# A state-space kernel that takes every row of B by broadcast DMA instead of from TensorE

**Profile.** How to read it: one execution, slowest core, us unless ns; L and a number is a source line. 1 busy time by engine, 2 the same in 40 slices (tenths; PEclk the granted TensorE clock), 3 DMA queues, 4 the chain that set the end, 5 groups by cost and what they waited for, 6 DMA issues and landing times. The chain is left out here.

```text
span 3937.0 us, 37599 instructions
## 1 busy us (share of the span) xinstructions
PE 3301.8 (84%) x8972; PEld 1458.0 (37%) x8972; DVE 3467.9 (88%) x2562; ACT 2316.7 (59%) x3458; POOL 3344.6 (85%) x1514
## 2 busy tenths in 40 slices
PE   3899989899989889899889898999998889964580
PEld 1333333333333333333333333333333333324580
DVE  1999999999999999999999999999999999993235
ACT  2666666666666666666666666666666666621230
POOL 0999999999999999999999999999999999973207
PEclk8999999999999999999999999999999999985795
DMA  6332333333333333333333233333233333320222
GB/s 187 104 103 92 102 101 101 103 104 102 98 101 103 102 102 98 95 105 108 102 101 100 93 102 103 102 104 102 92 100 101 100 103 101 97 89 24 60 62 80
DMA packets 241047, 386.75 MB, mean 98 GB/s; under 512 B 25376, under 2 KB 69792, under 8 KB 240448
## 3 DMA queue, kind: packets, MB, share of 16 engines
q1 hardware_dynamic: 236736, 375.98, 31.3%
q0 software_dynamic: 4096, 8.40, 0.7%
HBM read 362.26 MB, written 22.02 MB: 98 GB/s over the span
## 5 line engine op out<-in xcount | busy, mean ns | idle before, releaser
L1099 POOL TENSOR_TENSOR ch<-h_state,c_bcast 128x1024 f32<-128x1024 f32 x1024 | 2462.4, 2421 | 239.0 <-DVE h_state L899 235.6
L899 DVE TENSOR_TENSOR_SCAN h_state<-ps_decays,dbu 128x1024 f32<-128x1024 f32 x1024 | 2315.8, 2276 | 76.3 <-ACT ps_decays L738 76.3
L503 PE MATMUL ps_sum<-ch,ident_sb 128*128 128x512 f32 x4096 | 1924.9, 597 | 20.7 <-DVE gated L871 20.0
L738 ACT ACTIVATE ps_decays<-delta,a_sb 128x510 f32<-128x510 f32 x2048 | 1322.1, 679 | 934.8 <-DVE h_state L899 932.7
L503 PEld LDWEIGHTS ps_sum<-ch,ident_sb 128*128 128x128 f32 x4096 | 764.7, 191 | 851.1 <-issue 819.6
L888 DVE TENSOR_TENSOR dbu<-du,ps 128x1024 f32<-128x1024 f32 x768 | 921.0, 1199 | 33.3 <-PE ps L495 30.9
L1109 POOL TENSOR_TENSOR dbu<-du,b_bcast 128x1024 f32<-128x1024 f32 x256 | 602.5, 2353 | 0.1
L495 PE MATMUL ps<-bc_parts,sel_sb 96*128 96x512 bf16 x768 | 296.3, 386 | 273.0 <-DVE dbu L888 271.9
L432 PE MATMUL ps<-layer_in,w_tap_sb 128*128 128x512 f32 (+3 forms) x1024 | 482.8, 594 | 3.0 <-ACT sp_relu L720 1.4
L432 PEld LDWEIGHTS ps<-layer_in,w_tap_sb 128*128 128x128 f32 x1024 | 195.5, 191 | 250.7 <-issue 248.9
L495 PEld LDWEIGHTS ps<-bc_parts,sel_sb 96*128 96x128 bf16 x768 | 74.2, 97 | 566.7 <-DVE dbu L888 401.1
(11 more groups left out here) (110 smaller groups left out, 2046.7 us busy)
## 6 DMA issues: line engine op xcount, KB each, us to landing
c_bcast<-bc_hbm SPq DMA_DIRECT2D x1024, 256.0 KB, 3.2
b_bcast<-bc_hbm SPq DMA_DIRECT2D x256, 256.0 KB, 3.7
sorted_x<-zero_rows SPq DMA_DIRECT2D x1, 4608.0 KB, 33.8
u<-sorted_x SPq DMA_DIRECT2D x18, 256.0 KB, 2.9
sorted_y<-u SPq DMA_DIRECT2D x18, 256.0 KB, 2.4
x_stage<-in_x SPq DMA_DIRECT2D x16, 256.0 KB, 4.0
bc_hbm<-dt_rows SPq DMA_DIRECT2D x64, 64.0 KB, 2.9
out<-z_gate SPq DMA_DIRECT2D x16, 256.0 KB, 2.4
```

What stands on the lines that cost most here:

```text
L503: last = pe.matmul(ps_y[h], ident_sb[:, :], ch[:, n % RING, h, :], start=(n == 0), stop=(n == D_STATE - 1))
L738: act.activation(ps_decays[:, n % 2, h * T:(h + 1) * T].rearrange("p (s t) -> p s t", s=SPT)[:, :, 1:SEQ], delta[:, k % 2, h, :].rearrange ...
L899: dve.tensor_tensor_scan(h_state[:, n % RING, :], ps_decays[:, n % 2, :], dbu[:, n % RING, :], 0.0, ALU.mult, ALU.add).then_inc(scanned, 1)
L1099: pool.tensor_tensor(ch[:, n % RING], h_state[:, n % RING, :].rearrange("p (h t) -> p h t", h=HALVES), c_bcast[:, n % C_RING, :].unsqueeze ...
```

**Old kernel.**

| what | value |
|---|---|
| median of 3 runs | 3940.07 us (3937.69 to 3942.11) |
| profiled execution, its own time | 3938.79 us |
| its span in the trace | 3937.0 us |
| VectorE busy | 3467.9 us (88%) |
| GpSimd busy | 3344.6 us (85%) |
| TensorE busy | 3301.8 us (84%) |
| ScalarE busy | 2316.7 us (59%) |
| mean rate of DMA | 98 GB/s |

**Computes.**

```python
x_dbl = jnp.einsum('bld,ed->ble', u, wx)
dt = x_dbl[..., :DT_RANK]
Bm = x_dbl[..., DT_RANK:DT_RANK + D_STATE]      # D_STATE = 16
Cm = x_dbl[..., DT_RANK + D_STATE:]
delta = jax.nn.softplus(jnp.einsum('blr,dr->bld', dt, wdt) + bdt)
dA = jnp.exp(jnp.einsum('bld,dn->bldn', delta, A))
dBu = jnp.einsum('bld,bln->bldn', delta * u, Bm)
def step(h, inp):
    dA_t, dBu_t, C_t = inp
    h = dA_t * h + dBu_t
    y = jnp.einsum('bdn,bn->bd', h, C_t)
    return (h, y)
```

**Patch.** B is no longer split in three parts, and TensorE neither subtracts the parts nor broadcasts rows. All sixteen rows of B of a step are loaded from HBM by broadcast DMA into a ring of four rows in SBUF, in index order, and both VectorE and GpSimd read their products' B from it. The loads of B are woven with those of C in SyncE's one queue. The selection and subtraction matrices and their two loads are gone, ScalarE makes two copies a step of the projection instead of five, and the router's logits keep the PSUM bank that the broadcasts had.

```diff
+B_RING = 4
-        b_bcast = sb("b_bcast", [P, len(ON_POOL), T])
+        b_bcast = sb("b_bcast", [P, B_RING, T])
...
-            def load_b(s, k, i):
-                wait(sp, pool_dbu_ready, (s - 1) * len(ON_POOL) + i + 1)
-                sp.dma_start(b_bcast[:, i, :], bc_hbm.ap()[k % 2, ON_POOL[i]:ON_POOL[i] + 1, :].to_broadcast([P, T])
-                             ).then_inc(b_loaded[i], 16)
+            def load_b(s, k, n):
+                before_s, before_n = (s, n - B_RING) if n >= B_RING else (s - 1, n - B_RING + D_STATE)
+                if before_n in ON_POOL:
+                    wait(sp, pool_dbu_ready, before_s * len(ON_POOL) + ON_POOL.index(before_n) + 1)
+                else:
+                    wait(sp, dbu_ready, before_s * len(ON_DVE) + ON_DVE.index(before_n) + 1)
+                sp.dma_start(b_bcast[:, n % B_RING, :], bc_hbm.ap()[k % 2, n:n + 1, :].to_broadcast([P, T])
+                             ).then_inc(b_loaded[n % B_RING], 16)
...
             def step(s):
-                for n in range(D_STATE - LOADED_AHEAD, D_STATE):
+                for n in range(LOADED_AHEAD, D_STATE):
                     load_c(s, s, n)
+                    load_b(s, s, n - B_RING)
                 if not is_last(s):
                     store_c(s + 1, s + 1)
-                    for n in range(LOADED_AHEAD):
-                        if n < len(ON_POOL):
-                            load_b(s + 1, s + 1, n)
-                        load_c(s + 1, s + 1, n)
+                for n in range(B_RING):
+                    load_b(s, s, n + D_STATE - B_RING)
+                    if not is_last(s):
+                        load_c(s + 1, s + 1, n)
+                if not is_last(s):
+                    for n in range(B_RING):
+                        load_b(s + 1, s + 1, n)
+                        load_c(s + 1, s + 1, n + B_RING)
...
-            def broadcast_b(s, k, n):
-                if n == 0:
-                    pe.wait_ge(bc_lo, s + 1)
-                wait(pe, dbu_ready, s * len(ON_DVE) + ON_DVE.index(n))
-                pe.matmul(ps_b[:, :], sel_sb[:, n, :], bc_parts[:, k % 2, :], start=True, stop=True).then_inc(b_ready, 1)
...
-            def split_high(p, k):
+            def take_rows(p, k):
                 act.wait_ge(x_mm, p + 1)
                 wait(act, c_stored, 16 * p)
                 act.copy(bc_rows, ps_j[0:BC, :]).then_inc(bc_full, 1)
-                act.copy(bc_parts[0:2 * BC, k % 2, :], ps_j[0:2 * BC, :]).then_inc(bc_hi, 1)
...
-                dve.wait_ge(b_ready, s * len(ON_DVE) + ON_DVE.index(n) + 1)
+                dve.wait_ge(b_loaded[n % B_RING], 16 * (s * (D_STATE // B_RING) + n // B_RING + 1))
                 wait(dve, scanned, q - RING + 1)
                 dve.tensor_tensor(dbu[:, n % RING, :].rearrange("p (h t) -> p h t", h=HALVES), du[:, k % 2],
-                                  ps_b[:, :].unsqueeze(1).to_broadcast([P, HALVES, T]), ALU.mult).then_inc(dbu_ready, 1)
+                                  b_bcast[:, n % B_RING, :].unsqueeze(1).to_broadcast([P, HALVES, T]), ALU.mult).then_inc(dbu_ready, 1)
...
-                pool.wait_ge(b_loaded[i], 16 * (s + 1))
+                pool.wait_ge(b_loaded[n % B_RING], 16 * (s * (D_STATE // B_RING) + n // B_RING + 1))
```

More of the change, by code:

```diff
@@ L34 @@
 F32 = mybir.dt.float32
-BF16 = mybir.dt.bfloat16
 I32 = mybir.dt.int32
@@ L60 @@
 AT_SILU = 4
-AT_X, AT_HIGH = 6, 6
+AT_X, AT_ROWS = 6, 6
 LOADED_AHEAD = C_RING
-AT_REST, AT_MID, AT_REST2, AT_LOW = 7, 8, 8, 9
 AT_DELTA, AT_PARTS = 9, 10
@@ L81 @@
 HAND_OVER = 4
-PARTS = 3
+B_RING = 4
 SIGMOID_ONE = float(25 * np.log(2.0))
@@ L89, in sorted_blocks_of, with layer_stack_moe @@
     return -(-(blocks + EXPERTS - 1) // (2 * GROUP)) * 2 * GROUP
-def layer_stack_moe(nc, x, w_u, conv_w, w_z, w_x, w_delta, w_out, chan, a_log, sel, minus, ident, w_r, b_r, order, w1, w2, out):
+def layer_stack_moe(nc, x, w_u, conv_w, w_z, w_x, w_delta, w_out, chan, a_log, ident, w_r, b_r, order, w1, w2, out):
     tiles = x.shape[0] * x.shape[1] // T
@@ L124, in layer_stack_moe @@
         a_exp = sb("a_exp", [P, LAYERS * HALVES * D_STATE])
-        sel_sb = sb("sel_sb", [PARTS * BC, D_STATE, P], BF16)
         ident_sb = sb("ident_sb", [P, P])
@@ L136, in layer_stack_moe @@
         z_gate = sb("z_gate", [P, 2, HALVES, T])
-        minus_sb = sb("minus_sb", [2 * BC, P], BF16)
-        bc_parts = sb("bc_parts", [PARTS * BC, 2, T], BF16)
         dt_rows = sb("dt_rows", [P, T])
@@ L154, in layer_stack_moe @@
         ps_sum = ctx.enter_context(nc.psum_tensor("ps_sum", [P, HALVES * T], F32))
-        ps_b, ps_j = [bank(f"ps{i}") for i in range(2)]
+        ps_lg, ps_j = [bank(f"ps{i}") for i in range(2)]
         ps_y = [ps_sum[:, h * T:(h + 1) * T] for h in range(HALVES)]
-        ps_lg = ps_b
         quarters = [ps_decays[:, i // 2, i % 2 * T:(i % 2 + 1) * T] for i in range(4)]
@@ L212, in layer_stack_moe @@
                  "in_mm", "out_mm", "u_mm", "z_mm", "x_mm", "delta_mm",
-                 "b_ready", "y_mm",
+                 "y_mm",
                  "in_ready", "taps_ready", "u_taken", "z_taken",
-                 "u_ready", "z_ready", "bc_full", "c_stored", "bc_hi", "rest_mm", "bc_mid_s", "bc_lo", "dt_ready",
+                 "u_ready", "z_ready", "bc_full", "c_stored", "dt_ready",
                  "sp_abs", "sp_e", "sp_ln", "delta_ready", "du_ready",
@@ L226, in layer_stack_moe @@
          in_mm, out_mm, u_mm, z_mm, x_mm, delta_mm,
-         b_ready, y_mm,
+         y_mm,
          in_ready, taps_ready, u_taken, z_taken,
-         u_ready, z_ready, bc_full, c_stored, bc_hi, rest_mm, bc_mid_s, bc_lo, dt_ready,
+         u_ready, z_ready, bc_full, c_stored, dt_ready,
          sp_abs, sp_e, sp_ln, delta_ready, du_ready,
@@ L238, in layer_stack_moe @@
          x2_ready, stats2, mv2, var2_s, rstd2_s, o_ready, stored0, stored1) = [sem(n) for n in names]
-        b_loaded = [sem(f"b_loaded{i}") for i in range(len(ON_POOL))]
+        b_loaded = [sem(f"b_loaded{i}") for i in range(B_RING)]
         c_loaded = [sem(f"c_loaded{i}") for i in range(C_RING)]
@@ L244, in layer_stack_moe @@
         gathered = [gathered0, gathered1, gathered2, gathered3]
-        WEIGHT_DMAS = 12
+        WEIGHT_DMAS = 10
         MAX_FOUND = 3
@@ L293, in _ @@
                              (w_z_sb[:, :, :], w_z), (chan_sb[:, :, :, :], chan),
-                             (w_x_sb[:, :, :, :], w_x), (w_delta_sb[DT_ROWS, :, :], w_delta), (a_sb[:, :], a_log), (sel_sb[:, :, :], sel), (minus_sb[:, :], minus),
+                             (w_x_sb[:, :, :, :], w_x), (w_delta_sb[DT_ROWS, :, :], w_delta), (a_sb[:, :], a_log),
                              (w_out_sb[:, :, :, :], w_out), (w_r_sb[:, :], w_r)):
@@ L343, in _ @@
             for n in range(LOADED_AHEAD):
-                if n < len(ON_POOL):
+                if n < B_RING:
                     load_b(0, 0, n)
@@ L470, in project_x @@
                 last.then_inc(x_mm, 1)
[L472 to L480, removed]
             def project_delta(p, k, h):
@@ L484, in project_delta @@
                     pe.wait_ge(dt_ready, p + 1)
-                    pe.wait_ge(bc_lo, p + 1)
+                    pe.wait_ge(bc_full, p + 1)
                 else:
@@ L512, in step @@
             def step(s, k):
-                if is_step(s, 0):
-                    broadcast_b(s, k, 0)
-                    broadcast_b(s, k, 1)
                 for n in range(D_STATE):
[L517 to L521, removed]
                     if n == AT_X and not is_last(s):
@@ L539, in step @@
                             project_z(s + 1, k + 1, n - AT_Z)
[L540 to L543, removed]
                         if n in (AT_DELTA, AT_DELTA + 1):
@@ L566, in _ @@
             project_x(0, 0)
-            subtract_parts(0, 0, 0)
-            subtract_parts(0, 0, 1)
             for h in range(HALVES):
@@ L702, in take_dt @@
                 act.copy(dt_rows[DT_ROWS, :], ps_j[DT_ROWS, :]).then_inc(dt_ready, 1)
[L704 to L710, removed]
             def softplus_parts(p, k, h):
@@ L761, in step @@
                             silu_z(s + 1, k + 1)
-                        if n == AT_HIGH:
-                            split_high(s + 1, k + 1)
+                        if n == AT_ROWS:
+                            take_rows(s + 1, k + 1)
                             take_dt(s + 1, k + 1)
[L765 to L768, removed]
                         if n in (AT_PARTS, AT_PARTS + 1):
@@ L789, in _ @@
             silu_z(0, 0)
-            split_high(0, 0)
+            take_rows(0, 0)
             take_dt(0, 0)
-            split_mid(0, 0)
-            split_low(0, 0)
             for h in range(HALVES):
@@ L1103, in inputs @@
             def inputs(s, k, n):
-                i = ON_POOL.index(n)
-                pool.wait_ge(b_loaded[i], 16 * (s + 1))
+                pool.wait_ge(b_loaded[n % B_RING], 16 * (s * (D_STATE // B_RING) + n // B_RING + 1))
                 pool.wait_ge(du_ready, s + 1)
@@ L1109, in inputs @@
```

(4 more changed lines are left out.)

**Effect.** The kernel now needs 24.3% more time.

The changed kernel takes 4895.6 us (median of 4 runs, 4890.8 to 4896.7), the kernel before 3938.9 us beside it. The ratio is 1.2426, 95% interval [1.2411, 1.2441]: 957 us or 24% slower, 15 us for each of the 64 steps.

What follows compares the result with a forecast made beforehand. VectorE bounds the kernel before, GpSimd close behind; after the change GpSimd does. Its delay by VectorE's products, +531 us, gives 4471, and waits for B, +128, give 4599; predicted 4590 us, range 4440 to 4760.

Steps and rivals of the forecast that it cites:

- That the kernel gets slower, by GpSimd and VectorE getting in each other's way: VectorE's twelve products a step, both inputs in SBUF, delay GpSimd's weighings by up to 0.99 us each; slower, chance 0.95.
- GpSimd becomes the bound, 61.6 us a step, 4471 us: GpSimd's 49.7 us a step gains up to 11.9 from VectorE's twelve products; over 64 steps +531 us.
- VectorE loses only 0.16 us a product: VectorE's twelve products go from 1.20 to 1.36 us, 1.9 us a step, about what its waits give back.
- Taking TensorE's broadcasts away buys little, about 3880 us without the lock: TensorE is not in front; if products don't delay GpSimd, VectorE's waits go, about 3880 us; faster by over 0.2%: chance 0.03.
- Waits for B cost 2 us a step, 128 us in all: GpSimd's products for 6, 9 and 12 wait for B loads queued behind C loads; 2 us a step net, +128 us.

**Why the prediction missed its size.**

**The main cause, outright.** The change does two things that cost. First, all twelve of VectorE's products a step now read two operands from SBUF, and for that VectorE and GpSimd shut each other out (the lock). Second, the rows of B are issued so late in SyncE's queue that both engines wait for them. Each costs about 590 us by itself, and the two together cost 4895.6 - 3868.9 = 1027 us above a kernel that has neither. That kernel is 70 us faster than the one before, for TensorE no longer makes the broadcasts, and so the change costs 957 us. The four times, with B replaced by a fixed PSUM operand in the lower line:

| | rows of B late (issue order of the change) | rows in time (ring of eight) |
|---|---|---|
| product reads SBUF twice | 4895.6 us (the change) | 4466.8 us |
| product reads PSUM and SBUF | 4456.7 us | 3868.9 us |

The lock is worth 4466.8 - 3868.9 = 598 us with rows in time and 439 us with late ones; the lateness is worth 588 us without the lock and 429 us with it. They overlap by 159 us; a likely reason, not shown, is that an engine that waits for a row is not in the other's way. The kernel before, at 3936 to 3939 us, has neither.

**That the kernel gets slower, by GpSimd and VectorE getting in each other's way: right.** The kernel before with only the products' B operand moved from PSUM to a fixed SBUF tensor took 4528.3 us, 593 us more, with no load added. That they exclude each other, and do not share, is shown by the trace of the changed kernel: of 526 products that began with over 0.1 us of an operation of GpSimd still to run, 517 ended 1.07 to 1.09 us after that operation's end, however much of it had been left.

**GpSimd becomes the bound, 61.6 us a step, 4471 us: right for the lock alone, not for the change.** With the ring of eight, where no row is late, GpSimd was busy for 98% of a stretch, a step took 61.8 us and the kernel 4466.8 us; there the weighing measured 3.00 us against 2.42. In the changed kernel itself GpSimd was busy for only 84%, the step took 68.6 us, and waits for B made the difference.

**VectorE loses only 0.16 us a product: wrong.** It lost 1.96 - 1.20 = 0.76 us on the mean, 9.1 us a step in place of 1.9. The 0.16 came from the one such operation of the kernel before, the sum that makes delta, which at its usual place in the step began just before a GpSimd operation ended. It gave the price of that one meeting. In the changed kernel a product that began 0.24 us into a weighing took 3.17 us, and one that began with no GpSimd operation under way took 1.19. Whoever comes second waits for the other's whole operation. The Trainium skill, "SBUF — State Buffer", section "SBUF: two separate sides", says the same: a VectorE operation with two SBUF inputs and a GpSimd operation that reads SBUF contend for an exclusive lock that is held for the whole instruction. The trace agrees, with its 3.17 us. It was luck that this error had little effect on the time for the lock: with rows in time VectorE lost 1.70 - 1.20 = 0.50 us a product and was busy for 58.9 us a step, which still fitted inside GpSimd's 61.8.

**Taking TensorE's broadcasts away buys little, about 3880 us without the lock: right.** With 32 loads, rows in time and a PSUM operand the kernel took 3868.9 us, 67 us under the one before. Of that VectorE's idle time ahead of products gives 33.3 - 2.5 = 31 us, ahead of scans 76.3 - 50.7 = 26 us.

**Waits for B cost 2 us a step, 128 us in all: the step that failed.** On top of the lock they cost 4895.6 - 4466.8 = 429 us, 6.7 us a step, over three times the term. The prediction saw the place of the fault, a B load that stands in the queue behind the C load that waits for weighing i, and counted it only for GpSimd's products for 6, 9 and 12. It held VectorE's waits at nothing. VectorE sat idle for 507 us ahead of products for rows of B, above all those of index 4 (301 us), 11 (102 us) and 8 (94 us). GpSimd sat idle for 340 us, all of it for rows 9 and 12: row 6, which the prediction named, was never late.

With the products' operand in PSUM the effect of VectorE's waits stands alone. Where the rows came in time VectorE was busy for 979 of 1000 us, so it could make up nothing; with late rows it waited 590 us for them, and the kernel took 588 us longer.

The rows are late because a ring closes. VectorE makes the product for i+4 ahead of the scan for i+3. So weighing i ends, B is issued and lands after about 4.4 us, then come the product of 1.2 us and the scan of 2.3 us, and only then can weighing i+3 start. That is some 8 us from the end of one weighing to the start of the third after it. In a step of 53.3 us there are 3 x 53.3 / 16 - 2.4 = 7.6 us for it if weighings come evenly. By even spacing the shortfall would be under 2 us a step, an estimate from these figures. That the rest comes of weighings that bunch is likely and was not shown. Row 12, on GpSimd, and what follows it also wait once a step behind the store of B and C; SyncE waited 224 us for that store in total, where it was 155. The landing times moved too, from 3.7 to 4.2 us for a row of B and from 2.9 to 4.0 for the store.

**That it is the issue order** is shown by moving each B load up two C loads, which also takes row 12 out from behind the store, with a ring of four unchanged: with the PSUM operand the time fell from 4456.7 to 3863.8 us and the waits for B went to nothing.

The range of 4440 to 4760 us missed the time because of that one term: the kernel before at 3936, 531 for the lock less what the broadcasts gave back (as predicted, and as the ring of eight measured) and 429 for the rows make 4896.

**What stays open.** TensorE's granted clock in the stretch of 500 to 1500 us fell from 1.00 to 0.87 of its full level, and its sums took 690 ns where they had taken 597; between levels of 1.2 and 2.4 GHz this is time spent at the lower one, in an engine that has more gaps. With rows in time and a PSUM operand it was 0.96. What part of the 957 us came through the slower sums was not separated. How the lateness divides between the queue order in mid-step and the wait for the store was not tried alone either: moving the loads up removed both at once. Of the waits for B in the kernel with late rows and a PSUM operand, those for rows 4 to 11, ahead of which no store stands, make about 660 us on the two engines, and those for rows 12 and 13 about 300; how that turns into time is not known. And the early loads were not tried with both of the products' inputs in SBUF.

**What to carry to other kernels.**

Before an operand of VectorE moves from PSUM to SBUF, look at what GpSimd is doing at that time: if it is nearly always busy, each such operation delays one of the two by up to a whole operation of the other. Don't take the price from a single meeting in the trace, whose phase may be a lucky one. And a load that stands in an in-order queue behind one that waits for later work is as late as that work: follow the ring from the load through every in-order engine back to what it waits for, and compare its length with the time a step leaves, before buying a deeper ring.

**What the runs showed that was not expected.**

The same operation with two SBUF inputs, 128x1024 in f32, took from 1.19 us to 3.43 us on VectorE, by nothing but when it began; when no GpSimd operation is in the way it is as fast as with a PSUM operand (1.19 us). The Trainium skill, "VectorE: DVE Perf Modes", section "Why `tensor_tensor` can't do 2×_2P or 4×", has the second read port taken by the second tensor; that fits these rows, where the second input in PSUM leaves the weighings at 2.42 us and the second input in SBUF brings them to 2.8 to 3.0 us. The scans, one input in PSUM, stayed at 2.27 us throughout.

Twelve more broadcasts of 256 KB a step cost less than taking TensorE's broadcasts away gave back: at 163 GB/s in the stretch of 500 to 1500 us, against 101 before, the kernel with early loads and a PSUM operand took 1.9% less time than the one before. What the loads cost by themselves was not separated from that gain.
